# Eight staged loops that end one pair sooner, with the last pair written out

### Which function is being tuned?

```python
x = x + _L0_attn_a_ref(_layernorm(x), ...)   # attention with a learned relative bias
x = x + _L0_ffn_ref(_layernorm(x), ...)      # 8 experts, one per token
x = x + _L0_attn_b_ref(_layernorm(x), ...)   # causal linear attention
x = x + _L0_ffn_ref(_layernorm(x), ...)
x = x + _L1_attn_a_ref(_layernorm(x), ...)   # attention with relative keys
x = x + _L1_ffn_ref(_layernorm(x), ...)      # shared expert and 2 of 8 routed ones
x = x + _L1_attn_b_ref(_layernorm(x), ...)   # causal softmax attention, head width 64
x = x + _L1_ffn_ref(_layernorm(x), ...)
```

### What was edited?

The pair loop ends one pair sooner and the last pair is written out. There the batch number is a plain integer, so that work for batches that do not exist is left out, and waits on that work are lowered to the last batch that exists. All stages get the same treatment; the core of the diff:

```diff
     for u in range(2):
         unit(u, u)
-    with engine.Fori(1, count // 2) as pair:
+    with engine.Fori(1, count // 2 - 1) as pair:
         for u in range(2):
             unit(pair * 2 + u, u)
+    for u in range(2):
+        unit(count - 2 + u, u)
+
+def exists(n, count):
+    return not isinstance(n, int) or n < count
+
+def at_most(n, count):
+    return min(n, count) if isinstance(n, int) else n
...
-            each_pair(sp, c["batches"], lambda n, u: stack_up(n + 2, u))
+            each_pair(sp, c["batches"], lambda n, u: stack_up(n + 2, u) if exists(n + 2, c["batches"]) else None)
             for u in range(2):
-                sp.wait_ge(stacked[u], stack_count(c["batches"] + u, u))
+                sp.wait_ge(stacked[u], stack_count(c["batches"] - 2 + u, u))
...
-                pe.wait_ge(xt_sb, n + 3)
-                pe.wait_ge(qk_sb, n + 3)
-                pe.wait_ge(v_sb, n + 2)
+                pe.wait_ge(xt_sb, at_most(n + 3, c["batches"]))
+                pe.wait_ge(qk_sb, at_most(n + 3, c["batches"]))
+                pe.wait_ge(v_sb, at_most(n + 2, c["batches"]))
... (stage 7, TensorE)
-                    scores(far, u if v < 2 else 1 - u, fv)
+                    if has_far:
+                        scores(far, u if v < 2 else 1 - u, fv)
                     values(n, u, v)
-                    for k, i in enumerate(AT_VISIT[v][:3]):
+                    for k, i in enumerate(AT_VISIT[v][:3] if has_next else ()):
... (stages 6 and 8, VectorE)
-                add_bias(pair + 1, u)
-                if u:
+                gate = exists(pair + 1, blocks // 2)
+                if gate:
+                    add_bias(pair + 1, u)
+                if gate and u:
                     gate_front(pair + 1, g_step, g_settle)
-                multiply(n + 1, 1 - u, 0)
+                if exists(n + 1, blocks):
+                    multiply(n + 1, 1 - u, 0)
... (stages 2 and 4, TensorE)
-                products(n + 1, 1 - u)
+                if exists(n + 1, blocks):
+                    products(n + 1, 1 - u)
... (stage 5, TensorE)
-                    scores(n, u, visit + 2) if visit + 2 < VISITS else scores(n + 1, 1 - u, visit + 2 - VISITS)
+                    if visit + 2 < VISITS:
+                        scores(n, u, visit + 2)
+                    elif exists(n + 1, c["batches"]):
+                        scores(n + 1, 1 - u, visit + 2 - VISITS)
... (stage 5, sync engine)
-            sp.wait_ge(stacked, STACK * (c["batches"] + 2))
+            sp.wait_ge(stacked, STACK * c["batches"])
```

### Where does the old version spend its time?

How to read it: one execution, slowest core, us unless ns; L and a number is a source line. 1 busy time by engine, 2 the same in 40 slices (tenths; PEclk the granted TensorE clock), 3 DMA queues, 4 the chain that set the end, 5 groups by cost and what they waited for, 6 DMA issues and landing times. The chain is left out here.

```text
span 4111.2 us, 109089 instructions
## 1 busy us (share of the span) xinstructions
PE 3783.8 (92%) x33950; PEld 2835.7 (69%) x33950; DVE 2815.2 (68%) x10304; ACT 2378.0 (58%) x6474; POOL 1299.1 (32%) x1705
## 2 busy tenths in 40 slices
PE   4999998889989799999999997979999999999898
PEld 3666666667767588888888884436777777777644
DVE  6999998668877455555555556885666666666698
ACT  4999998322224455555555553226777676766522
POOL 2222222333332433333333332103434343433311
PEclk9999999899989899999999998989999999999999
DMA  5444444000000212222222221000000000000000
GB/s 109 40 39 39 39 40 39 5 9 0 0 3 3 27 24 23 23 23 23 23 23 23 23 23 17 0 22 1 1 1 1 1 1 1 0 1 1 12 18 20
DMA packets 137032, 74.01 MB, mean 18 GB/s; under 512 B 10897, under 2 KB 135217, under 8 KB 136369
## 3 DMA queue, kind: packets, MB, share of 16 engines
q1 hardware_dynamic: 136880, 72.44, 14.2%
HBM read 14.74 MB, written 4.19 MB: 5 GB/s over the span
## 5 line engine op out<-in xcount | busy, mean ns | idle before, releaser
L685 POOL TENSOR_SCALAR c_prob<-c_prob,c_share 128x128 f32<-128x128 f32 (+1 forms) x1032 | 427.4, 426 | 700.7 <-DVE c_share L809 699.2
L2061 ACT ACTIVATE r_prob<-banks,r_nmax 128x256 f32<-128x256 f32 x1028 | 406.7, 477 | 406.7 <-DVE r_nmax L2147 353.4
L2147 DVE TENSOR_REDUCE r_nmax<-banks 128x2 f32<-128x512 f32 x514 | 331.2, 686 | 415.1 <-PE banks L2276 415.1
L2268 PE MATMUL banks<-r_kt,r_spread 128*128 128x256 f32 x2064 | 491.8, 381 | 14.4 <-DMA r_stack<-r_parts 14.4
L379 ACT ACTIVATE a_prob<-a_sc,a_nmax 128x256 f32<-128x256 f32 x1026 | 450.7, 505 | 45.1 <-DVE a_nmax L451 41.5
L730 ACT ACTIVATE c_prob<-c_sc,c_nmax 128x128 f32<-128x128 f32 (+1 forms) x1038 | 458.6, 448 | 1.5 <-DVE c_nmax L799 1.5
L451 DVE CUSTOM_DVE_ANT_0 a_sc<-banks,a_bias 128x256 f32<-128x256 f32 x1028 | 388.0, 418 | 66.0 <-PE banks L551 54.0
L2268 PEld LDWEIGHTS banks<-r_kt,r_spread 128*128 128x128 f32 x2064 | 374.4, 191 | 56.1 <-issue 15.5
L799 DVE CUSTOM_DVE_ANT_0 c_sc<-banks,c_mask 128x128 f32<-128x128 f32 (+1 forms) x1040 | 308.7, 352 | 135.0 <-issue 50.1
L561 PE MATMUL banks<-ident,a_prob 128*128 128x128 f32 x2048 | 315.5, 277 | 27.5 <-ACT a_pt L388 17.8
L1234 DVE SCALAR_TENSOR_TENSOR g_fresh<-banks,g_weight,g_fresh 128x128 f32<-128x128 f32 x1024 | 291.8, 342 | 13.0 <-PE banks L1075 9.5
(11 more groups left out here) (287 smaller groups left out, 8027.5 us busy)
## 6 DMA issues: line engine op xcount, KB each, us to landing
a_stack<-a_parts SPq DMA_DIRECT2D x408, 64.0 KB
r_stack<-r_parts SPq DMA_DIRECT2D x408, 64.0 KB
x_stream<-in_x SPq DMA_DIRECT2D x8, 512.0 KB, 7.2
a_bias<-in_a_bias SPq DMA_DIRECT2D x4, 1024.0 KB, 8.7
out<-x_stream SPq DMA_DIRECT2D x16, 256.0 KB, 2.3
g_w<-in_g_w SPq DMA_DIRECT2D x2, 512.0 KB, 3.7
f_w<-in_f_w SPq DMA_DIRECT2D x4, 128.0 KB
g_w_in<-in_g_in SPq DMA_DIRECT2D x2, 256.0 KB, 2.5
```

Of the source, the lines that this page charges most:

```text
L685: ins = nc.gpsimd.tensor_scalar(prob[:, at, span], prob[:, at, span], 0.0, share[:, at, t:t + 1], ALU.add, ALU.mult)
L2061: ins = nc.scalar.activation(prob[:, s % 4, i, :], ps_s[:, s % 4, i * SEQ:(i + 1) * SEQ], ACT.Exp, bias=nmax[:, s % 4, i:i + 1], scale=-1.0)
L2147: nc.vector.tensor_reduce(nmax[:, s % 4, :], ps_s[:, s % 4].rearrange("p (i k) -> p i k", i=2), AX.X, ALU.min).then_inc(m_done, 1)
L2268: nc.tensor.matmul(ps_s[:, s % 4, i * SEQ:(i + 1) * SEQ], spread[:, u, q0:q0 + UQ].rearrange("p q h t -> p (q h t)"), kt[:, u, :], start=i ...
```

### How fast was the old version?

| | |
|---|---|
| profiled execution, its own time | 4112.97 us |
| span in the trace | 4111.2 us |
| TensorE busy | 3783.8 us, 92% |
| VectorE busy | 2815.2 us, 68% |
| ScalarE busy | 2378.0 us, 58% |
| GpSimd busy | 1299.1 us, 32% |

### Did it help?

Faster: a run takes 0.9% less time than it did.

The changed kernel takes 4077.79 us (four runs, 4074.07 to 4081.46) against 4113.6 us for the kernel before, measured beside it: ratio 0.991 with the interval 0.9898 to 0.9922, so 36 us or 0.9% faster. The prediction was 4063 us, 50 us faster, with a range of 4048 to 4080; the measured time lies 2 us inside its upper end.

A forecast was written before the change was run, and what follows sets the result against it. Stages run serially, each tail bounded by its filling engine or transfer waits. Savings 14 + 7 + 9 + 10 + 2.5 + 7 + 4 = 53 us, less 3 for fresh code, gave 4063 us, range 4048 to 4080.

The forecast's parts named there:

- The main cause of the gain: All eight stages: they run one after another, so what a stage's tail loses or gains goes straight into the time.
- The two transfer waits: Ends of stages 1 and 5: waits for stacking queries and keys of nonexistent batches go, 9.7 and 4.1, together 14 us.
- Stage 5's products: End of stage 5: full TensorE drops two score visits, bias products, transposes and projections; part returns as drain latency; 7 us.
- Stages 6 and 8: Ends of stages 6 and 8: VectorE, busy 18.77 of 20, loses gating and two products, about 5 us each, 10.
- Stage 7: End of stage 7: TensorE drops the next batch's projection until ScalarE takes over; 9 us of a 34 us batch.
- the steady loops stay as they are: All stages: the change acts only on each stage's last two batches or blocks, leaving the loops unchanged.
- The allowance for fresh code: Whole kernel: 3 us taken off the 53 us sum for fresh code.
- the way to a slower kernel: Written-out last pairs, loaded to run once, stall engines over 7 us in each of eight stages: 4120 us; slower 0.02.
- Stage 3: End of stage 3: dropped work for nonexistent batches or blocks saves 4 us, by the same reading of busy engines.
- The expert stages 2 and 4: Ends of stages 2 and 4: dropped work saves 7 us together, by the same reading of busy engines.
- stage 1: End of stage 1: dropped work saves 2.5 us, beside 9.7 us for its transfer wait; 12.2 in all.

### Why was the prediction right in direction and 14 us too hopeful?

**The main cause of the gain.** Each stage waits for all engines and transfers, so what its tail sheds is gained. This held: seven of eight stages became shorter, by 39.5 us together in the profiled execution. 13.8 us of that are two waits for transfers, the rest is work for batches that do not exist. The eighth, stage 7, became 7.9 us longer, which leaves 31.6 (4111.2 to 4079.6 us of span; 36 in the medians).

**The two transfer waits: right.** The forecast gave 14 us to copies for batches that do not exist. The waits at the ends of stages 1 and 5 fell from 10.95 to 1.31 and from 5.36 to 1.18 us, 13.8 together. With 12 such copies put back at the end of stage 1 the wait was 7.66 us again, and the next stage began 6.5 us later. For stage 5 the two traces alone say so.

**Stage 5's products: right.** For score products that TensorE no longer computes, 7 us were forecast beside the wait; the stage gave 11.36 in all, 4.2 of them the wait. No run took these products apart from the rest.

**Stages 6 and 8: right in kind, too small.** VectorE fills these stages, and 5 us of its work were to go in each. They gave 12.1 us against 10. Stage 8 alone gave 5.5 in the profiled execution, where it began late (last section), and 8.5 to 9.4 in three other builds of the change in which it did not.

**Stage 7: the step that failed.** The sum took 9 us off for the projection that TensorE no longer does, up to where ScalarE would take over, and the text held that "the steady loops stay as they are". The size of the first half is nearly right: with the loops of ScalarE and VectorE brought to better places, the time from the first to the last batch's result was 1019.6 us against 1027.6, so the shorter tail earns 8.0. ScalarE did not take over, though: it is busy 7.88 of the last 20 us, and was 13.61. The second half is wrong. The loop's instructions stay, but the written-out pairs of the stages ahead moved them, and each of the 13 jumps from the loop's end back to its start now costs about 1.1 us more (14.6 / 13). So stage 7 became 7.9 us longer instead of 9 shorter: 14.6 lost and 8.0 earned, with a first result 1.7 us later than before. Those 17 us are the largest part of what the forecast missed. What shows it: 21 idle instructions (increments of a semaphore that nobody reads) on ScalarE, put ahead of the loop in the kernel before, lengthened stage 7 by 13.9 us and the kernel from 4116.35 to 4127.22 us, with the new stalls of the changed kernel (2.25 and 1.29 us at one jump, 2.19 and 1.14 there) and 69 more loads of code. Six on VectorE lengthened stage 7 by 8.4 us. With stage 7's own code put back in the changed kernel to what it was before, it was still 14.2 us longer than before.

The stall is a load of code, as far as the traces can tell. With ScalarE's loop in the bad place there were 65 to 69 more loads of 8.1 KB, 5 for each jump, and the engine stood still behind the jump, waiting for nothing else that the trace shows. The Trainium skill, page "Runtime: NRT & Kernel Launch", section "Instruction fetch mechanics", has the mechanism: "A taken branch whose target isn't in the current 2-page window forces a DMA fetch of the target page before execution can continue — an ifetch stall." The trace agrees in that the loads and the stalls come with the jumps; the size of the window no run here shows. The packets, 8.1 KB on this queue, are half of the 16 KiB blocks that the Trainium skill gives there, and the measurement decides.

**The allowance for fresh code: the right worry in the wrong place.** I took off 3 us, and named as the way to a slower kernel that code that runs once stalls the engines over 7 us in each stage. In the seven other stages no cost of that size shows: all became shorter. The place of a loop behind the new code cost 14.6 us.

**Stage 3: 4 us forecast, 0.5 measured.** I costed its dropped work as if TensorE were full to the end. Its last 12 us are a chain of one engine waiting for the next, and in this execution TensorE was at its lower clock (1.2 GHz) for most of them. Windows of the end of stage 3, columns as above (window and length, busy us of PE, PEld, DVE, ACT and POOL, clock, DMA share, GB/s), before:

```profile
1189.00:1201.00 12.00, 7.61 (x104) 5.99 (x100) 8.37 (x25) 2.20 (x5) 2.94 (x6) 0.85 0.00 1
```

and after:

```profile
1175.00:1187.00 12.00, 7.37 (x68) 5.46 (x68) 5.08 (x19) 1.36 (x3) 0.00 (x0) 0.58 0.00 0
```

TensorE issues 68 matmuls in place of 104 and is busy 7.37 us in place of 7.61: at a mean granted clock of 0.58 instead of 0.85 fewer products take as long. The dropped work does not always bring this. Five builds of the change have the same code in this stage. Where the granted clock of the last 12 us was 0.56 and 0.58, in two of them, the time from the stage's first to its last result was 304.0 and 304.3 us, against 304.6 before; in the three where it was 0.85 to 0.97, it was 301.8 to 302.3. The same window in one of those:

```profile
1173.10:1185.10 12.00, 5.40 (x93) 3.94 (x84) 7.25 (x22) 1.96 (x4) 0.00 (x0) 0.97 0.00 0
```

So by these five builds the dropped work is worth 2.3 to 2.8 us, and the lower clock took some 2 of them back in the execution shown.

**What cancelled.** The expert stages 2 and 4 gave 4.5 us of 7, stage 3 0.5 of 4, and stage 1 1.1 less than its 12.2. These terms were too large by 7 us together; the 2 us more from stages 6 and 8 and the 3 taken off in advance cover most of that. That these errors nearly cancel is luck, and the time stayed inside the range only because that reached 17 us above the likeliest time.

**What stays open.** Why one place of a loop is good and the next bad isn't settled. Places were chosen to be equal modulo 128 instructions, a load's size, to a place whose cost was known or to a new one: on ScalarE 58 was bad three times, 37 and 88 good; on VectorE 52 was bad and 46 good, each in more than one kernel. That fits a period of 128, and no more is claimed. The two engines' losses do not add: 12.8 us (ScalarE alone) and 8.5 (VectorE alone), but 14.6 with both. The traces suggest why: TensorE stops once a jump ahead of a projection, for 16.6 us in all for ScalarE when only that one's loop was moved, 11.0 for VectorE when only that one's was, and 17.6 with both, all of it for ScalarE. So it would be waiting for whichever comes later; no run tests this. Stage 7's first result also came 1.7 us late in the changed kernel, which no run explains.

### What carries over to other kernels?

Writing out the last pass of a look-ahead loop pays what the tail sheds on the engine that fills it and the transfers that the stage's end would wait for. But all code added ahead of a loop moves it: compare the time of one pass of every loop behind the change, and the count of instruction loads, before against after, and if passes have become longer with "issue" waits behind the jump back, try a few idle instructions ahead of the loop (30 on ScalarE returned 7 us here; 122 on VectorE cost 4 where they stood). Where a drain is a chain of engines waiting for one another, cost dropped work below its busy time: here 0.5 to 2.8 us came of 4.

### What was not expected of the hardware?

A hardware loop of 279 instructions on ScalarE jumped back with no wait of its own at one place and with 2.2 and 1.1 us of stalls at another, 21 instructions further on enough to change it; a loop of 384 on VectorE stalled at each jump at either place, for 2.66 and 0.73 us or for 2.63 and 1.26.

Stage 8's start came in two lengths. TensorE, timeline before, second round of the products:

```profile
3876.60 3.76 PE L1055 MATMUL banks<-g_xt,g_w_in 128*128 128x512 f32 x4
...
3882.45 1.96 PE L1055 MATMUL banks<-g_xt,g_w_in 128*128 128x512 f32 x4
```

and after:

```profile
3850.58 3.76 PE L1092 MATMUL banks<-g_xt,g_w_in 128*128 128x512 f32 x4
...
3857.60 3.76 PE L1092 MATMUL banks<-g_xt,g_w_in 128*128 128x512 f32 x4
```

The first round runs at the lower of the two levels (1.2 GHz, granted clock 0.50) in both kernels; the second has the higher one before (1.00) and still the lower one after (0.50), and the stage's first result came 3.3 us later. Around the boundary TensorE was busy 2.71 of 12 us before and 2.42 after (3864 to 3876 and 3838 to 3850 us). This does not come with the change alone: three more builds of this study began stage 8 3.1 to 3.2 us late, two of them the kernel before with increments in stage 7, and three builds of the change began it within 0.7 us of before. Stages 3 and 6 began up to 3.7 and 3.1 us later in some traces too, with a granted clock in the first 30 us of 0.54 against 0.72 and 0.64 against 0.76. Such late starts may be much of the 7 us between the fastest and the slowest run of the changed kernel; this wasn't isolated.
